# Top-p graph kernel: groups of 64 columns, six full-width levels, and a second round on groups ahead of the exhaustive search

## The edit

The full-width levels go from seven to six in both steps. The groups of step 1 have 64 columns, so 52 groups and 416 candidates a row; the levels on candidates run from level 6 to 14 (eight of them; they were six). Where a row of a tile is flagged, a second round now runs first: `hi` of the rows with too few candidates is lowered to the largest eighth candidate, all groups give their 8 largest again, and the levels on candidates run from 6 to 26. Only if a row is still flagged does the exhaustive search run. `eight_below`, `threshold`, `any_flag`, `search_all` and `keep_near` are as they were.

```diff
-    PASSES = 7
-    FINE = 13
+    PASSES = 6
+    FINE, FINEST = 14, 26
...
-    GROUP = P
+    GROUP = 64
...
-        PARTS = ((0, 9), (9, 18), (18, NGR))
-        PART = 9 * GROUP
-        near, near2, near3 = [masked[:, a:a + CAND] for a in (PART, PART + CAND, 0)]
+        PARTS = ((0, 18), (18, 36), (36, NGR))
+        PART = 18 * GROUP
+        near, near2, near3 = [masked[:, a:a + CAND] for a in (PART, CAND, 0)]
...
-            def search_near():
+            def search_near(finest):
...
-                for k in range(PASSES, FINE):
+                for k in range(PASSES, finest):
...
-                nc.vector.tensor_scalar(hi_fine, c["t"], ratio(FINE) * (1 + 1e-6), None, ALU.mult)
+                nc.vector.tensor_scalar(hi_fine, c["t"], ratio(finest) * (1 + 1e-6), None, ALU.mult)
...
-                nc.vector.tensor_scalar(least_of, least_of, c["v_star"], None, ALU.is_ge)
+                nc.vector.tensor_scalar(too_few, least_of, c["v_star"], None, ALU.is_ge)
...
-                nc.vector.scalar_tensor_tensor(out=flags[:, 0:1], in0=c["tmp"], scalar=least_of, in1=c["tmp2"],
+                nc.vector.scalar_tensor_tensor(out=flags[:, 0:1], in0=c["tmp"], scalar=too_few, in1=c["tmp2"],
                                                op0=ALU.max, op1=ALU.max)
+                dve.drain()
+
+            def lower_hi():
+                c = col
+                nc.vector.tensor_scalar(c["t"], c["hi"], 1 / (ratio(PASSES) * (1 + 1e-6)), None, ALU.mult)
+                nc.vector.tensor_scalar(too_few, too_few, -BIG, BIG, ALU.mult, ALU.add)
+                dve.drain()
+                nc.vector.tensor_tensor(least_of, least_of, too_few, ALU.add)
+                dve.drain()
+                nc.vector.tensor_tensor(c["hi"], c["hi"], least_of, ALU.min)
                 dve.drain()
...
-                search_near()
+                search_near(FINE)
                 threshold(m)
                 flag_near()
                 with dve.If(any_flag() != 0):
-                    search_all(m)
-                    keep_counted(m)
+                    lower_hi()
+                    largest_of_groups(m)
+                    search_near(FINEST)
+                    threshold(m)
+                    flag_near()
+                    with dve.If(any_flag() != 0):
+                        search_all(m)
+                        keep_counted(m)
+                    with dve.Else():
+                        keep_near(m)
+                    dve.drain()
                 with dve.Else():
                     keep_near(m)
```

More of the change, by code:

```diff
@@ L127, in build_top_p_gnn @@
         st6, moments = w8[:, 0:6], cols[:, 30:32]
-        more_cols = sb("more_cols", [P, 38], f32)
+        more_cols = sb("more_cols", [P, 40], f32)
         S_part = [[more_cols[:, 2 * i + h:2 * i + h + 1] for h in range(2)] for i in range(3)]
@@ L138, in build_top_p_gnn @@
         part_sum = more_cols[:, 31:34]
-        least_of, need, hi_fine = [more_cols[:, 34 + k:35 + k] for k in range(3)]
+        least_of, need, hi_fine, too_few = [more_cols[:, 34 + k:35 + k] for k in range(4)]
         stage = [(E[i][:, 0:D].rearrange("p (c a) -> p c a", c=DC), E[i][0:DA, D:D + P], E[i][:, D + P:D + 2 * P],
```

## The computation

```python
def _adj_from_feats(Xa, W1, W2, W3):
    logits = (Xa @ W1) @ W2 @ (Xa @ W3).T / TAU
    order = jnp.argsort(-logits, axis=1)
    vals = jnp.take_along_axis(logits, order, axis=1)
    csum = jnp.cumsum(jax.nn.softmax(vals, axis=1), axis=1)
    k_i = jnp.sum(csum < P_TOP, axis=1) + 1              # P_TOP = 0.9
    ...                                                  # keep the k_i largest of each row
    return jax.nn.softmax(masked, axis=1)
h = relu(layernorm(x)); S = adj + eye; R = S / S.sum(axis=1, keepdims=True)
Xf = Xa = h; Z = 0
for s in range(2):
    A = _adj_from_feats(Xa, W1, W2, W3)
    Xf = R @ Xf
    Xa = A @ Xa
    Z = Z + Xf @ U1s[s] + Xa @ U2s[s]
out = x + layernorm(h + Z) * gamma + beta
```

## Where the time went without the edit

| what | value |
|---|---|
| time, median of 3 runs | 4078.71 us (4078.32 to 4080.63) |
| profiled execution: its own time, its span | 4079.78 us, 4078.0 us |
| VectorE (DVE) busy in the span | 3118.6 us, 76% |
| TensorE (PE) busy in the span | 2987.4 us, 73% |
| ScalarE (ACT) busy in the span | 2129.7 us, 52% |
| step 0, 400 to 1700 us (1300 us) | PE busy 1199.20 us, DVE 1050.35 us, granted clock 0.98 |
| step 1, 2150 to 2250 us (100 us) | PE busy 0.00 us, DVE 86.56 us, granted clock 0.50 |
| step 1, 3350 to 3450 us (100 us) | PE busy 91.13 us, DVE 80.97 us, granted clock 0.95 |

### Its profile

One profiled execution on the slowest core, in us unless ns is written; L12 is line 12 of the kernel. 1 busy time (PEld: TensorE's weight loads), 2 busy tenths in 40 slices (PEclk: granted clock), 3 DMA queues, 4 the chain that ended last, 5 costly groups with the idle time before them and its releaser, 6 DMA issues.

```text
span 4078.0 us, 50221 instructions
## 1 busy us (share of the span) xinstructions
PE 2987.4 (73%) x13600; PEld 1510.4 (37%) x13650; DVE 3118.6 (76%) x7802; ACT 2129.7 (52%) x3356; POOL 586.6 (14%) x787
## 2 busy tenths in 40 slices
PE   4469999999999999957450698886054088889887
PEld 3334444444444444423220343443022034434433
DVE  4588878878778778833878887788888887888774
ACT  3334444444544444414560588877055078888881
POOL 3200101110010101100010122121011021222213
PEclk8689999999999999978785798988577589989888
DMA  5212121221221212213100010111000001111111
GB/s 164 70 44 68 70 81 65 71 79 60 77 81 60 77 61 76 82 38 117 66 26 0 26 52 26 52 41 37 0 26 26 0 28 50 45 33 52 32 45 35
DMA packets 124275, 218.07 MB, mean 53 GB/s; under 512 B 28021, under 2 KB 47989, under 8 KB 120691
## 3 DMA queue, kind: packets, MB, share of 16 engines
q1 hardware_dynamic: 124018, 215.46, 16.2%
HBM read 136.17 MB, written 79.23 MB: 53 GB/s over the span
## 4 chain that ended last, share of the span: by engine, by line
PE 37%; DVE 28%; ACT 13%; issue 9%; ACTq 6%; DVEq 2%; another core or an unknown queue 1%; DMA 1%; POOLq 1%; POOL 1%; SPq 1%
DVE masked L830 8%; DVE masked L841 7%; ACT unread L580 6%; PE pA L1289 6%; PE pA L1290 5%; PE pA L1291 5%; ACTq L579 5%; PE pZ L1229 4%; PE pT L1273 4%; PE pL L1264 3%; PE pR L1291 2%; PE pR L1289 2%; PE pR L1290 2%; PE pT L1281 2%
## 5 line engine op out<-in xcount | busy, mean ns | idle before, releaser
L830 DVE SCALAR_TENSOR_TENSOR masked<-E,cols 128x3327 bf16<-128x3327 f32 x223 | 821.7, 3685 | 16.0 <-issue 1.0
L1264 PE MATMUL pL<-K,qs 128*128 128x512 bf16 (+1 forms) x1042 | 272.6, 402 | 609.8 <-DVE E L816 510.1
L1289 PE MATMUL pA<-XA,ring 128*128 128x512 f16 x1352 | 531.4, 393 | 0.0
L1290 PE MATMUL pA<-XA,ring 128*128 128x512 f16 x1352 | 528.4, 391 | 0.0
L1291 PE MATMUL pA<-XA,ring 128*128 128x512 f16 x1352 | 525.9, 389 | 0.0
L608 ACT ACTIVATE ring<-pT 128x512 f16<-128x512 f32 (+1 forms) x364 | 206.4, 567 | 595.1 <-PE pT L1273 595.1
L545 ACT ACTIVATE E<-E,cols 128x1664 f32<-128x1664 f32 x88 | 147.4, 1676 | 513.4 <-DVE cols L824 513.4
L1264 PEld LDWEIGHTS pL<-K,qs 128*128 128x128 bf16 x1092 | 96.3, 104 | 796.2 <-DVE E L816 612.2
L1229 PE MATMUL pZ<-U,xT 128*128 128x512 f32 x832 | 374.2, 592 | 1.5 <-ACT xT L497 1.5
L816 DVE TENSOR_SCALAR_CACHE_REDUCE E<-pL 128x512 f32<-128x512 f32 (+1 forms) x308 | 193.3, 653 | 126.3 <-PE pL L1264 123.1
L1273 PE MATMUL pT<-ident,E 128*128 128x128 f32 x1144 | 190.1, 293 | 124.8 <-ACT ring L614 59.6
(11 more groups left out here) (254 smaller groups left out, 5763.9 us busy)
## 6 DMA issues: line engine op xcount, KB each, us to landing
AD<-in_adj_dram SPq DMA_DIRECT2D x25, 1663.5 KB
rt_dram<-ring SPq DMA_DIRECT2D x156, 256.0 KB, 2.0
ring<-rt_dram SPq DMA_DIRECT2D x156, 256.0 KB, 2.7
zt<-h_plus_z SPq DMA_DIRECT2D x52, 256.0 KB, 2.8
h_plus_z<-XN SPq DMA_DIRECT2D x26, 256.0 KB, 2.1
xa_next<-xah SPq DMA_DIRECT2D x26, 256.0 KB, 2.0
h_plus_z<-zt SPq DMA_DIRECT2D x26, 256.0 KB, 2.0
XA<-xa_next SPq DMA_DIRECT2D x2, 3328.0 KB, 16.8
```

What stands on the lines that cost most here:

```text
L830: nc.vector.scalar_tensor_tensor(out=choice[:, 0:N], in0=E[par][:, 0:N], scalar=c["t"], in1=E[par][:, 0:N], op0=ALU.is_gt, op1=ALU.mult, a ...
L1264: last = nc.tensor.matmul(pL[(par + c) % 2][:, 0:w], qs[par][:, a, :], K[:, c * CHUNK:c * CHUNK + w], start=(a == 0), stop=(a == 2))
L1289: nc.tensor.matmul(acc[:, :], whi, xhi, start=(b == 0), stop=False)
L1290: nc.tensor.matmul(acc[:, :], whi, xlo, start=False, stop=False)
```

## Expected

TensorE's waits at the logits for VectorE's exhaustive searches in step 1 were the time to remove: 4079 - 465 + 35 + 40 + 255 = 3944 us if second rounds settle all; predicted 3940 us, range 3720 to 4200.

## Measured

The edit cost 2.3% of the run time.

The changed kernel took 4175.15 us (median of four runs, 4171.22 to 4183.22) against 4079.67 us before: a ratio of 1.0232 with a 95% interval of 1.0212 to 1.0253. It is slower by 2.3%, where 3940 us had been forecast. The profiled execution spans 4169.2 us, 91.2 us more than the 4078.0 us of before.

A forecast was written before the change was run, and what follows sets the result against it.

The forecast's parts named there:

- give back 465 us: Step 1, logits: TensorE's waits for VectorE in three exhaustive-search tiles, about 465 of 510.1 us, which the change can take away.
- 255 us of second rounds: Step 1: flags in about five tiles, each second round some 51 us, half of it twenty candidate levels; 255 us added.
- ordinary tiles of step 1 were to cost 35 us: Step 1: VectorE's added work about uses up its slack, so 1.5 us a tile is added, 35 us in all.
- step 0 was to cost 40 us: Step 0: the bracket twice as wide may crowd some rows; one fallback of some 40 us is allowed.
- crowded groups: Step 1 flags: window doubles, group halves, so as many entries per group but twice as many groups; five flagged tiles expected.
- five forecast: Step 1: flags expected in about five tiles instead of three, from twice as many groups.
- 6.6 us net: VectorE, every tile of step 1: 10.9 us more for doubled candidates and groups, about 4.3 us less for one full-width level.
- the estimates for the level saved, maxima, candidate levels and replacing: VectorE, step 1, per tile: level saved about 4.3 us; maxima 1.6, candidate levels 3.9, replacing 3.3 us added.
- 5.6 us of waiting as slack: VectorE, step 1: waits about 4.0 us a tile for ScalarE's levels and 1.6 us for logits, absorbing most added work.
- TensorE being full: Step 0: TensorE is busy 1199 of 1300 us, so a level saved on VectorE gives nothing.
- the worth of an exhaustive search: Step 1: about 465 us of TensorE's wait at the logits belong to three exhaustive-search tiles, 157.5 us at the longest.
- the opposite outcome: Step 1: second round runs in vain before the exhaustive search, 3 x 51 + 35 + 40, about 4305 us; slower given 0.28.

## Afterwards

### Why the prediction was wrong

In what follows a flagged tile is one of step 1 that ran the exhaustive search of 27 full-width levels, an ordinary tile any other, and an interval the time from one tile's mask to the next one's.

**Main cause: the second round is pure cost on these inputs.** It ran in two tiles and cleared neither; both went on to the exhaustive search. With it taken out, and groups of 64 and six levels kept, the kernel took 4017.75 us in place of 4175.15 us, 1.6% faster than before instead of 2.3% slower. Of the 157 us, 98 us are the two vain rounds and 56 us are 2.26 us in each of 25 intervals of step 1, whose branch to `keep_near` became dearer with the round's code in between (idle 3.7 us ahead of it, 1.1 us without the code).

Set against the forecast: the flagged tiles were to give back 465 us for 255 us of second rounds, 210 us net, and gave 71 us (excess over ordinary tiles 478.8 us before, 408.0 us after); ordinary tiles of step 1 were to cost 35 us and cost 142 us; step 0 was to cost 40 us and cost 2 us; the first tile of step 1 and the tail, not in the sum, cost 18 us. The 465 us were read rightly (TensorE stood 157.5, 156.4 and 156.8 us at the logits for the three tiles); what was wrong is that a second round would take them away.

**Why it cleared nothing.** The prediction took the flags to be crowded groups, more than eight entries between threshold and upper end, which a lowered end resolves. That was the step that failed. In a kernel that leaves out the tests of the sum and flags rows for crowding alone, no tile was flagged, and the time was 3768.5 us. The flags came from the sum: with probes in the three flagged tiles of the kernel before, it was short there by over 1e-4 of the goal; in the two flagged tiles of the changed kernel the right threshold lay below the first one by less than one part in a million. In step 1 some columns are near copies of each other (in step 0 27 rows keep the same single column, counted in float64 from the inputs), and the entries that come of them agree up to rounding; that these are the rows flagged is inferred from how close the two thresholds lie. The last candidate step takes the eight largest entries below an end with a margin of one part in a million, and a run of entries that differ by less uses the eight up. Twenty-six levels instead of fourteen do not part what lies inside that margin. Stepping `hi` to the float32 number just below the first threshold did: no exhaustive search ran, and the kernel took 3873.13 us. Such runs lie at the threshold of 186 rows, spread over all 26 tiles (counted likewise), so why just these two tiles are flagged stays open. The round itself works for what it was built for: with groups of 128 and six levels seven tiles were crowded, and it settled all seven at 39.7 us each.

**Number of flagged tiles: five forecast, two found.** The reasoning that twice as many groups with the same mean give more crowded rows had no basis in the trace, which showed that tiles were flagged but not by which test. By crowding not one tile was flagged. The third tile of before was settled by the first round. In the inputs just one row, in that tile, has eight or more entries (27) above its threshold and below the end of 13 levels, and with 14 levels no row has; this is counted in float64, and no run changed that level alone.

**Ordinary tiles of step 1: +1.5 us forecast, +5.7 us measured (62.27 to 67.95 us), 142 us over 25 intervals.** The extra work was put at 6.6 us net. From the first instruction of the search behind the wait for ScalarE's levels (L1009) to the mask, the mean ordinary tile took 52.1 us before and 60.7 us after, so 8.6 us more; 2.5 us of it is the idle time at the branch, which had not been counted, and the estimates for the level saved, maxima, candidate levels and replacing were within 1 us each. The other error was to count 5.6 us of waiting as slack. The 4.0 us of waiting for ScalarE were used up, but the 1.6 us of waiting for logits could not be: from 3300 to 3950 us it grew from 15.8 to 21.4 us. At the mean 8.6 us more work, 3.2 us less waiting ahead of L1009 and 0.5 us more for copying the logits make up the 5.7 us to within 0.2 us. VectorE now comes late, so TensorE stands 7.5 us a tile ahead of the logits (67.9 us in nine tiles; before, 2.4 us in ten). Its waits from 3320 to 3950 us, before and after:

```profile
PE pX L1222 <- ACT XN L664: 51.5, 10, 5.4
...
PE pL L1264 <- DVE E L816: 1.7, 7, 0.2
PE pL L1264 <- DVE AD L816: 0.7, 3, 0.2
```

```profile
PE pL L1285 <- DVE E L816: 46.0, 6, 10.2
...
PE pL L1285 <- DVE AD L816: 21.9, 3, 7.9
```

Before, TensorE stood 5.1 us a tile ahead of the transposes behind the logits (pX), waiting for ScalarE; that wait is gone. The mean granted clock of these 630 us is 0.91 in both kernels: it did not fall as a whole, but a stretch at the lower level now lies on the logits. Here are two windows around the logits of one tile, before and after (window; busy us and count of PE, PEld, DVE, ACT, POOL; granted clock; DMA share; GB/s):

```profile
3390.30:3396.00 5.70, 4.94 (x24) 1.85 (x22) 4.50 (x15) 5.29 (x11) 0.00 (x0) 1.00 0.00 0
```

```profile
3499.00:3507.00 8.00, 6.91 (x27) 3.25 (x27) 5.04 (x22) 3.75 (x8) 0.00 (x0) 0.60 0.00 0
```

The granted clock is 1.00 before and 0.60 after. The logits' products start 216 ns apart before (2.4 GHz); after, the first five do so too, and those behind the wait start 427 ns apart (1.2 GHz). Copying the logits of the tile shown out takes VectorE 7.1 us, and 6.7 us at the median, in place of 5.0 us. The Trainium skill, "TensorE: Matmul & The Clock Gate", Part 1, gives 426.7 ns cold and about 215.7 ns warm for a moving size of 512; the trace agrees at both levels.

**Step 0: no gain and one fallback forecast, +2.2 us measured, but by two larger terms.** The prediction read 1199 us busy of 1300 as TensorE being full. It was not: 8% was idle, and VectorE was often the later one (from 860 to 1540 us TensorE waited for it 20.8 us at the logits; after, not at all). With a level less the mean interval fell from 61.6 to 58.4 us (23 intervals, 72 us), and the first mask came 5 us earlier. Two windows of step 0 show it, before and after, with columns as above:

```profile
860.00:1540.00 680.00, 622.75 (x2984) 320.75 (x2994) 550.87 (x931) 306.92 (x531) 63.48 (x66) 0.98 0.21 72
```

```profile
860.00:1540.00 680.00, 650.74 (x3164) 336.50 (x3177) 533.10 (x920) 327.87 (x563) 78.65 (x69) 1.00 0.21 74
```

In the same 680 us TensorE is busy for 28 us more and VectorE for 18 us less; at the start of its searches VectorE now waits 57.7 us for ScalarE's exponentials, where it waited 5.8 us for them before. Not all of the gain need be the level: before, 28.3 us of idle time with the cause "issue" stood at the same place, in every second tile, and 25.5 us ahead of the mask (L1032), where 13.7 us are left; what shortened the latter no run shows. The wider bracket then gave it back: two tiles (9 and 22 of the 26) fell back, with intervals of 101.8 and 101.0 us, 80 us together over two ordinary ones of before. In the inputs these are the only two with a row of more than eight entries (11) below the six-level end and not below the threshold.

**What was right.** The price of a second round (51 us forecast, 49.2 us measured by its removal), of a fallback in step 0 (about 40 us each; two came, one was allowed), and the worth of an exhaustive search (155 us forecast, 154.8 us the excess of a flagged tile without the second round) held. The prediction had also named the opposite outcome, a second round in vain in three tiles, and put it at about 4305 us. It came to 4175 us: one tile fewer needed both searches, some 210 us less, and step 0 cost 38 us less, while ordinary tiles cost 107 us more than the sum had for them. That 4175 us lies inside the stated range of 3720 to 4200 us is luck: the range reached past the time of before, and the errors of 139 us in the flagged and 107 us in the ordinary tiles stopped short of its end.

### What to carry to other kernels

A count in the trace shows how often a slow path ran, not which condition opened it: before building or pricing a cheaper path, find out which test fires, by flagging with one test at a time or with a probe that writes a line of its own. A bracket with a safety margin cannot part values that lie inside the margin; step below the value instead. Waiting at an engine is slack only if its cause stays as it is when that engine becomes the late one.

### What the runs showed of the hardware

The code of a branch that is hardly ever taken had a price in every tile: the idle time ahead of the other arm was 3.7 us with the second round's code in the branch and 1.1 us without. It does not simply grow with the code: with groups of 128, so half the maxima and replacements in the branch, it was 3.9 us in ordinary tiles, and in the kernel before with probes in its branch 3.8 us in place of 1.1 us. The Trainium skill, "Runtime: NRT & Kernel Launch", Instruction fetch mechanics, says that a taken branch to code outside the sequencer's window has to fetch it before execution goes on; the trace agrees in that the arm behind the second round's code starts later, but shows the time only as "issue" and not the fetch itself.

Halving the width of a maximum over 128 columns did not halve its time: 18 of 64 columns took 2.38 us together where 9 of 128 took 1.84 us, 0.13 us against 0.20 us each.
